# Graph attention and expert layer on one core: queries and keys laid out in pairs of heads, and the start of the program reordered

## The chip, the cores and the metric

The kernel runs on one core of a Trainium2 chip. The metric is the device time of one execution in microseconds (us), lower is better. Engines: TensorE (PE; its weight loads are PEld), VectorE (DVE), ScalarE (ACT), GpSimd (POOL) and SyncE (SP, here only a DMA queue). The engines run their own streams in order and meet at semaphores that the kernel sets by hand.

## The reference, cut to what matters

```
x = x + gnn(layernorm(x), h_neigh, adj)        # x 512x128, adj 512x512 of 0/1
x = x + ffn(layernorm(x))
gnn: msg = h_neigh + E[adj]; q = h@Wq.T+bq, k = msg@Wk.T+bk, v = msg@Wv.T+bv   # 8 heads of 16
     scores = q.k/4, masked where adj == 0; softmax; out = (attn@v)@Wo.T + bo
ffn: logits = x@Wr+br; the two largest of 8 experts with their softmax weights
     per expert: gelu((xn*g_e+b_e)@W1[e] + b1[e]) @ W2[e] + b2[e]; weighted sum   # 128 -> 512 -> 128
```

Only entries with adj = 1 count in the softmax, so `msg` is computed once as `h_neigh + E[1]`.

## The kernel before, in words

The 512 tokens are two halves of 256 (`TOK`), a half two tiles of 128 (`HT`). The 8 heads are two groups of 4 (`G`); a half with a group is a unit (`NU` = 4 units). Nothing is scheduled by a tool: each engine's order is written out in its block.

**Start.** The first half of x is normalised on DVE (`first_norm`, L847; `first_norm_b`, L859), with the reciprocal root from POOL (L285). PE transposes it (`transpose_xn1`, L365), projects keys (L400) and queries (`project_q`, L375). ACT writes the rounded part of keys and queries (L734, L736) and DVE the rest of each (L897, L867), so that matmuls of the fast four-byte type keep the accuracy: `q_part`, `k_part`.

**Picks.** `pick(n)` (L406) multiplies these parts with 0/1 matrices and so places, for a pair of heads, the rows in one PSUM bank, 64 rows a head. ACT's `head(n, a)` (L740) copies each head's 64 rows apart, so that every head starts at partition 0 of `QA` and `KA`. Rows 64 to 95 of both (`KROWS` = 96) are filled by POOL (`rest_rows`, L277): zeros in `QA`, ones in `KA`; two of those rows of `QA` later get the negative row maxima by a DMA of SP (L243), so that a matmul over 96 rows subtracts the maximum.

**Scores, first pass.** `score(n)` (L431) is one matmul 96x128 by 96x512 into one of two banks; DVE's `maximum(n)` (L906) adds the mask and takes the row maximum. There are 32. After 4, 8, 16, 24 and 32 of them `negative_maxima` (L918), `transpose_maxima` (L450), ACT's `maxima` (L753) and the DMA bring the maxima into `QA`.

**Scores, second pass.** `transposed_scores(n)` (L466), 32 of them: a bf16 matmul of the transposed mask (L483), two 96-row matmuls of `KA` and `QA` (L486), three banks in turn (`X_BANK`); ACT takes the exponential (L773). `weighted_values(q)` (L490), 8 of them, multiplies with V into two banks in turn (`O_BANK`), four heads side by side in 32 columns of the array each. The loop from L640 sets PE's order: one `transposed_scores`, one or two `score`, and now and then another piece. V is projected in two halves (`project_v`, L386: after score 7 and after the second transposed score), the second half of the queries after the first transposed score.

**Masks.** `maskb` is 0 or -1e9 in bf16: DVE computes the first half after the query rest (L903), POOL the second (L309). PE transposes them (`transpose_masks`, L594), ACT copies (L750).

**Experts.** 64 steps of `hidden` (L563), gelu on ACT (L822) and `expert_out` (L578), with DVE adding (L1033).

## Time and profile before

| | |
|---|---|
| median of 3 runs | 122.09 us (122.03 to 123.68) |
| the profiled execution, first to last instruction | 120.1 us |
| what lies around it (median less span) | 2.0 us |
| busy PE, PEld, DVE, ACT, POOL | 111.4, 90.4, 79.9, 74.3, 34.9 us |
| start of the first row maximum on DVE | 16.9 us |
| first transposed score on PE | 25.6 us |
| first expert matmul on PE | 60.6 us |

The profile gives one time of its own for the profiled execution, its span. Busy PE does not mean PE at its peak: matmuls are pipelined and a matmul's length in a row overlaps the next one's. What a matmul costs in a full stream is the distance between the starts of neighbouring rows.

### The profile page before, as it was taken

The numbers are of one execution on the slowest core, as the hardware profiler recorded it, in microseconds if no ns is written. First come the engines' busy times: TensorE is split into PE (matmuls) and PEld (weight loads), VectorE is DVE, ScalarE is ACT, GpSimd is POOL, SyncE is SP. The second block draws the span as 40 slices with busy tenths as digits, with TensorE's granted clock in tenths as the row PEclk, the third lists the DMA queues.
The fourth block names the chain that finished last, engine by engine and source line by source line (L and its number), as shares of the span: only waits on it lengthen the run. The fifth ranks groups of instructions, "written<-read, shape, count | busy, mean of one in ns | idle before, by whom it ended". The sixth has DMA issues, their size and how long they took to land.

```text
span 120.1 us, 2443 instructions
## 1 busy us (share of the span) xinstructions
PE 111.4 (93%) x846; PEld 90.4 (75%) x846; DVE 79.9 (67%) x265; ACT 74.3 (62%) x160; POOL 34.9 (29%) x45
## 2 busy tenths in 40 slices
PE   6649868989999999999999999999999999999992
PEld 2224555657667566766779999999899999999991
DVE  6783998976955887515795866976977555552221
ACT  2323268954898968758689857665635655565540
POOL 5555999932121244004024413902000000000000
PEclk9975699999999999999999999999999999999999
DMA  2999500236032005050000000000000100000001
GB/s 64 298 374 358 224 0 0 26 6 176 4 94 84 3 16 167 0 152 26 0 5 0 0 0 5 3 0 0 5 0 3 44 0 5 0 0 0 5 0 44
DMA packets 8427, 6.58 MB, mean 55 GB/s; under 512 B 629, under 2 KB 6864, under 8 KB 8416
## 3 DMA queue, kind: packets, MB, share of 16 engines
q1 hardware_dynamic: 7312, 5.89, 15.6%
q0 software_dynamic: 160, 0.08, 1.4%
q10 hardware_dynamic: 944, 0.46, 1.3%
q8 instruction: 7, 0.11, 0.4%
q14 instruction: 4, 0.03, 0.1%
HBM read 6.13 MB, written 0.26 MB: 53 GB/s over the span
## 4 chain that ended last, share of the span: by engine, by line
PE 79%; DVE 9%; ACT 4%; DMA 3%; POOL 1%; issue 1%; DVEq 0%; ACTq 0%; POOLq 0%
PE bank L588 22%; PE bank L574 7%; PE bank L575 6%; PE bank L576 6%; PE bank L501 6%; PE bank L446 6%; PE bank L483 6%; PE bank L486 5%; DMA x_sb<-in_x_dram 3%; DVE maskb L903 2%; ACT KA L745 2%; PE bank L400 2%; DVE junk L914 2%; DVE xn L862 2%; PE bank L710 1%; PE bank L391 1%
## 5 line engine op out<-in xcount | busy, mean ns | idle before, releaser
L822 ACT ACTIVATE PT<-bank,cols 128x256 f32<-128x256 f32 x64 | 30.1, 476 | 19.0 <-PE bank L576 19.0
L588 PE MATMUL bank<-w_sb,PT 128*128 128x128 f32 x240 | 36.5, 274 | 0.0
L588 PEld LDWEIGHTS bank<-w_sb,PT 128*128 128x128 f32 x240 | 31.8, 190 | 0.0
L914 DVE CUSTOM_DVE_ANT_0 junk<-bank,maskb 128x512 bf16<-128x512 f32 x32 | 21.6, 696 | 6.1 <-PE bank L446 5.9
L574 PE MATMUL bank<-xe_part,w_part 128*128 128x256 f32 x64 | 23.3, 364 | 0.0
L773 ACT ACTIVATE PT<-bank 128x512 f32<-128x512 f32 x32 | 18.1, 596 | 5.8 <-PE bank L486 5.3
L1033 DVE SCALAR_TENSOR_TENSOR acc<-bank,wexp,acc 128x128 f32<-128x128 f32 x32 | 9.8, 346 | 14.8 <-PE bank L588 14.0
L486 PE MATMUL bank<-QA,KA 96*128 96x256 f32 x64 | 18.2, 377 | 0.0
L575 PE MATMUL bank<-xe_part,w_part 128*128 128x256 f32 x64 | 18.0, 282 | 0.0
L576 PE MATMUL bank<-xe_part,w_part 128*128 128x256 f32 x64 | 18.0, 281 | 0.0
L324 POOL TENSOR_TENSOR w_part<-w_sb,w_part 128x512 fp32r<-128x512 f32 x8 | 10.3, 1292 | 24.5 <-ACT w_part L781 24.5
L446 PE MATMUL bank<-KA,QA 96*128 96x512 f32 x32 | 13.3, 431 | 0.7 <-DVE mx L914 0.5
L486 PEld LDWEIGHTS bank<-QA,KA 96*128 96x128 f32 x64 | 12.5, 196 | 0.9
L574 PEld LDWEIGHTS bank<-xe_part,w_part 128*128 128x128 f32 x64 | 12.2, 191 | 0.9 <-issue 0.4
L483 PE MATMUL bank<-maskT,identb 128*128 128x512 bf16 x32 | 12.4, 388 | 0.0
L575 PEld LDWEIGHTS bank<-xe_part,w_part 128*128 128x128 f32 x64 | 12.3, 192 | 0.0
L576 PEld LDWEIGHTS bank<-xe_part,w_part 128*128 128x128 f32 x64 | 12.1, 189 | 0.0
L1018 DVE TENSOR_TENSOR xe_part<-xe,xe_part 128x256 fp32r<-128x256 f32 x16 | 8.9, 553 | 0.5
L501 PE MATMUL bank<-PT,Va 128*32 128x256 f32 x128 | 8.6, 385 | 0.0
L446 PEld LDWEIGHTS bank<-KA,QA 96*128 96x128 f32 x32 | 5.9, 188 | 2.6 <-DVE mx L914 1.2
L1015 DVE TENSOR_SCALAR xe<-xn2T,cols 128x256 f32<-128x256 f32 x16 | 6.6, 410 | 1.1 <-ACT xn2T L785 0.7
L483 PEld LDWEIGHTS bank<-maskT,identb 128*128 128x128 bf16 x32 | 3.2, 101 | 5.2 <-issue 3.4
(147 smaller groups left out, 155.8 us busy)
## 6 DMA issues: line engine op xcount, KB each, us to landing
w_sb<-in_L_ffn_W_dram SPq DMA_DIRECT2D x16, 256.0 KB, 4.5
adj_sb<-in_adj_dram SPq DMA_DIRECT2D x2, 512.0 KB, 5.3
hn_sb<-in_L_gnn_h_neigh_dram ACTq DMA_DIRECT2D x1, 256.0 KB, 3.9
x_sb<-in_x_dram SPq DMA_DIRECT2D x1, 128.0 KB, 3.2
x_sb<-in_x_dram ACTq DMA_DIRECT2D x1, 128.0 KB, 3.7
out_dram<-acc SPq DMA_DIRECT2D x1, 128.0 KB, 1.8
out_dram<-acc SPq DMA_DIRECT2D x2, 64.0 KB, 1.5
w_sb<-in_L_gnn_Wk_dram SPq DMA_DIRECT2D x1, 64.0 KB, 3.6
```

The source lines that it names most:

```text
L324: pool.tensor_tensor(w1_part[:, e, 1, :], w1_sb[:, e, :], w1_part[:, e, 0, :].bitcast(F32), ALU.subtract).then_inc(w1part_ready, 1)
L446: pe.matmul(bank[S_BANK[n % 2]][:], QA[:, G * g + j, t * P:(t + 1) * P], KA[:, G * g + j, :], start=True, stop=True).then_inc(s_done, 1)
L483: pe.matmul(b[:], identb[:], maskT[:, 2 * ip:2 * ip + 2, half * TOK:(half + 1) * TOK], start=True, stop=False)
L486: last = pe.matmul(b[:, k * TOK:(k + 1) * TOK], KA[:, head, i * P:(i + 1) * P], QA[:, head, half * TOK:(half + 1) * TOK], start=False, sto ...
L501: last = pe.matmul(bank[O_BANK[u % 2]][HEAD_ROWS * j:HEAD_ROWS * (j + 1), 0:TOK], Va[:, i, G * g + j, :], PT[:, (G * q + j) % NP_RING, k * ...
L574: pe.matmul(b[:, 0:TOK], w[:, 0, :], xe_part[:, z, 0, :], start=True, stop=False)
L575: pe.matmul(b[:, 0:TOK], w[:, 0, :], xe_part[:, z, 1, :], start=False, stop=False)
L576: pe.matmul(b[:, 0:TOK], w[:, 1, :], xe_part[:, z, 0, :], start=False, stop=True).then_inc(f1_done, 1)
L588: last = pe.matmul(bank[S_BANK[m % 2]][:, t * P:(t + 1) * P], hid[:, n % NH_RING, t * P:(t + 1) * P], w2_sb[:, e, c, :], start=(c == 0 and ...
L773: act.activation(PT[:, n % NP_RING, :], bank[X_BANK[n % len(X_BANK)]][:], ACT.Exp).then_inc(exp_done, 1)
L822: act.activation(hid[:, n % NH_RING, :], bank[X_BANK[(NU * NX_U + n) % len(X_BANK)]][:, 0:TOK], ACT.Gelu, bias=cols[:, C_B1 + n % HALF_E:C ...
L914: dve.tensor_tensor_reduce(out=junk[:, n % 2, :], in0=bank[S_BANK[n % 2]][:], in1=maskb[:, unit[u][0] * HT + t, :], scale=1.0, scalar=-3e3 ...
```

## The change

Heads stay in pairs: `QA` and `KA` are 128 rows by 4 pairs, head one of a pair in rows 0 to 63, head two in rows 64 to 127. In each 64 rows, 48 are the three products of the parts, and rows 48 and 49 hold the maxima. One activation copies a pair, 128x512 for keys, and adds 1.0 by a per-partition bias (`one_rows`) in the two maxima rows, so POOL's fills go. The scores are matmuls over 64 rows; in the second pass the two heads of a pair follow each other, in different 64 rows of the array and different banks. `X_BANK` is now 4 banks, `O_BANK` one.

The rest is order. SP loads the row of E in place of POOL (second in its queue) and sends two DMAs for every set of maxima. POOL builds both identities and V's constants first, then computes the two reciprocal roots; it no longer computes masks. DVE computes the first masks ahead of the key rest, the second masks ahead of the first maximum, and copies the first pair's queries itself (`first_q_ready`). ACT takes the transposed key weights from DVE, and the first mask copy follows its first pair. The whole V projection follows score 7, the second half of the queries is projected after score 6.

```diff
-        S_BANK, X_BANK, O_BANK, MISC = [0, 1], [2, 3, 4], [5, 6], 7
+        S_BANK, X_BANK, O_BANK, MISC = [0, 1], [2, 3, 4, 5], 6, 7
-        QA = sb("QA", [KROWS, H, T], F32R)
-        KA = sb("KA", [KROWS, H, N], F32R)
+        QA = sb("QA", [P, NPAIR, T], F32R)
+        KA = sb("KA", [P, NPAIR, N], F32R)
...
@@ sync @@
-                sp.dma_start(QA[MAXROW:MAXROW + PARTS, G * g + a:G * g + b, half * TOK:(half + 1) * TOK].bitcast(F32),
-                             nmaxT[0:PARTS * (b - a), m, :]).then_inc(nmax_in if m else nmax_in_first, 16)
+                for side in range(2):
+                    sp.dma_start(QA[HROWS * side + MAXROW:HROWS * side + MAXROW + PARTS, (G * g + a) // 2:(G * g + b) // 2,
+                                    half * TOK:(half + 1) * TOK].bitcast(F32),
+                                 nmaxT[side * (b - a):(side + 1) * (b - a), m, :]).then_inc(nmax_in if m else nmax_in_first, 16)
...
@@ gpsimd @@
-            rest = [0]
-            rest_rows(QA[MAXROW:KROWS, 0:G, 0:TOK], 0.0)
-            first_rstd(0)
-            rest_rows(KA[MAXROW:KROWS, 0:G, :], 1.0)
-            first_rstd(1)
...
+            for half in range(NHALF):
+                ts = slice(half * HT, (half + 1) * HT)
+                pool.wait_ge(var1_ready, half + 1)
+                pool.tensor_tensor(rstd[:, ts], var_eps[:, ts], half_pow[:, 0:HT], ALU.pow).then_inc(rstd1_ready, 1)
...
@@ tensor: score @@
-                pe.matmul(bank[S_BANK[n % 2]][:], QA[:, G * g + j, t * P:(t + 1) * P], KA[:, G * g + j, :],
+                rows_h = slice(HROWS * side, HROWS * (side + 1))
+                pe.matmul(bank[S_BANK[n % 2]][:], QA[rows_h, pair, t * P:(t + 1) * P], KA[rows_h, pair, :],
                           start=True, stop=True).then_inc(s_done, 1)
...
@@ tensor: transposed_scores(v), v = 0 to 15 @@
+                banks = [bank[X_BANK[(2 * v + side) % len(X_BANK)]] for side in range(2)]
+                for side in range(2):
+                    if v >= 2:
+                        pe.wait_ge(exp_done, 2 * v + side - len(X_BANK) + 1)
+                    pe.matmul(banks[side][:], identb[:], maskT[:, 2 * ip:2 * ip + 2, half * TOK:(half + 1) * TOK], start=True, stop=False)
                 for k in range(2):
                     i = 2 * ip + k
+                    for side in range(2):
+                        rows_h = slice(HROWS * side, HROWS * (side + 1))
+                        last = pe.matmul(banks[side][:, k * TOK:(k + 1) * TOK], KA[rows_h, pair, i * P:(i + 1) * P],
+                                         QA[rows_h, pair, half * TOK:(half + 1) * TOK], start=False, stop=(k == 1))
+                        if k == 1:
+                            last.then_inc(st_done, 1)
...
@@ scalar @@
-                act.activation((QA if what else KA)[0:MAXROW, 2 * pair + a, at],
-                               bank[PICK_BANK[n]][64 * a:64 * (a + 1), at], ACT.Copy).then_inc(heads_ready, 1)
+                if what == 0:
+                    act.wait_ge(one_rows_ready, 1)
+                    act.activation(KA[:, pair, :], bank[PICK_BANK[n]][:], ACT.Identity, bias=one_rows[:]).then_inc(heads_ready, 1)
+                else:
+                    act.activation(QA[:, pair, (what - 1) * TOK:what * TOK], bank[PICK_BANK[n]][:, 0:TOK], ACT.Copy).then_inc(heads_ready, 1)
```

VectorE between the query rest of the first half and the first row maximum (`k_part`, `q_part` the rests; `maskb` the mask; `xn` the normalised x of the second half; `junk` the scratch output of a maximum). Before:

```order
L897 SCALAR_TENSOR_TENSOR k_part<-bank,cols,k_part 128x512
L867 SCALAR_TENSOR_TENSOR q_part<-bank,cols,q_part 128x256
L903 TENSOR_SCALAR maskb<-adj_sb 128x512 x2
L862 TENSOR_SCALAR xn<-x_sb,mv,rstd 128x128 x2
L914 ISA junk,mx<-bank,maskb 128x512
```

The same place in the changed kernel:

```order
L891 TENSOR_SCALAR maskb<-adj_sb 128x512 x2
L895 SCALAR_TENSOR_TENSOR k_part<-bank,cols,k_part 128x512
L865 SCALAR_TENSOR_TENSOR q_part<-bank,cols,q_part 128x256
L900 CAST QA<-bank 128x256
L849 BN_STATS stats<-x_sb 128x6 x2
L852 BN_AGGR mv<-stats 128x2 x2
L854 TENSOR_SCALAR var_eps<-mv 128x2
L904 TENSOR_SCALAR maskb<-adj_sb 128x512 x2
L860 TENSOR_SCALAR xn<-x_sb,mv,rstd 128x128 x2
L915 ISA junk,mx<-bank,maskb 128x512
```

The first masks moved ahead of the key rest; the statistics of the second half, POOL's former masks and the copy of the first queries now stand between the query rest and the first maximum.

TensorE around the second pass (bank numbers as the kernel has them; `O_sb` a transpose of the output, `PT` the exponentials). Before:

```order
L483 MATMUL bank3<-maskT,identb 128x512
L486 MATMUL bank3<-QA,KA 128x256 x2
L446 MATMUL bank1<-KA,QA 128x512
L510 MATMUL bank7<-ident,O_sb 128x128 x2
L501 MATMUL bank6<-PT,Va 32x256 x8
L483 MATMUL bank4<-maskT,identb 128x512
L486 MATMUL bank4<-QA,KA 128x256 x2
L446 MATMUL bank0<-KA,QA 128x512
```

The changed kernel:

```order
L499 MATMUL bank6<-PT,Va 32x256 x8
L478 MATMUL bank4<-maskT,identb 128x512
L478 MATMUL bank5<-maskT,identb 128x512
L483 MATMUL bank4<-QA,KA 128x256
L483 MATMUL bank5<-QA,KA 128x256
L483 MATMUL bank4<-QA,KA 128x256
L483 MATMUL bank5<-QA,KA 128x256
L440 MATMUL bank0<-KA,QA 128x512
L440 MATMUL bank1<-KA,QA 128x512
```

Two mask matmuls stand together, then four 64-row matmuls that alternate between the two banks, then two scores.

## Rows read from the trace of the kernel before

**Rows 1.** Windows: length, busy time of each engine, granted clock, DMA share, GB/s

```profile
8.00:9.00 1.00, 1.00 (x4) 0.65 (x5) 0.61 (x4) 0.15 (x2) 0.00 (x0) 0.50 1.07 396
14.00:15.00 1.00, 0.68 (x4) 0.37 (x2) 1.00 (x2) 0.52 (x2) 0.94 (x2) 0.85 0.02 6
32.00:44.00 12.00, 11.97 (x103) 8.23 (x106) 8.57 (x27) 11.27 (x26) 3.84 (x3) 1.00 0.15 45
```

**Rows 2.** Timeline of all engines, 0 to 17 us: start, length, instruction

```profile
5.91 1.97 DVE L862 TENSOR_SCALAR xn<-x_sb,mv,rstd 128x128 f32<-128x128 f32 x2 [0.21 <-POOL rstd L285]
5.93 1.80 POOL L279 MEMSET KA<- 32x2048 f32 x1
...
8.66 0.42 DVE L892 COPY xn1T<-bank 128x256 f32<-128x256 f32 x1 [0.39 <-PE bank L370]
...
8.74 2.08 PE L400 MATMUL bank<-msgT,wT 128*128 128x512 f32 x2
...
9.00 0.48 DVE L851 BATCH_NORM_STATS2 stats<-x_sb 128x6 f32<-128x128 f32 x2
...
12.78 2.94 DVE L903 TENSOR_SCALAR maskb<-adj_sb 128x512 bf16<-128x512 int32 x2
...
13.03 1.41 PE L423 MATMUL bank<-k_part,pick_k 128*128 128x512 f32 x2
...
14.24 0.43 PE L423 MATMUL bank<-q_part,pick_q 128*128 128x256 f32 x2
...
15.64 2.16 DVE L862 TENSOR_SCALAR xn<-x_sb,mv,rstd 128x128 f32<-128x128 f32 x2
...
16.91 0.89 DVE L914 CUSTOM_DVE_ANT_0 junk<-bank,maskb 128x512 bf16<-128x512 f32 x1
```

**Rows 3.** Chain that ended last: start, length, piece

```profile
55.88 0.61 DVE xn L961 x2
...
65.10 0.44 PE bank L588 x4
```

**Rows 4.** Timeline of PE, 22 to 24 us: V projection, then a score

```profile
22.70 0.48 PE L391 MATMUL bank<-bv_row,ones_row 1*128 1x128 f32 x2
23.11 0.49 PE L390 MATMUL bank<-wT,msgT 128*128 128x128 f32 x2
23.53 0.48 PE L391 MATMUL bank<-bv_row,ones_row 1*128 1x128 f32 x2
23.94 0.73 PE L446 MATMUL bank<-KA,QA 96*128 96x512 f32 x2
```

**Rows 5.** Timeline of PE, 38 to 41 us: second pass, in full stream

```profile
38.59 0.39 PE L483 MATMUL bank<-maskT,identb 128*128 128x512 bf16 x1
38.63 0.59 PE L486 MATMUL bank<-QA,KA 96*128 96x256 f32 x2
39.06 0.40 PE L446 MATMUL bank<-KA,QA 96*128 96x512 f32 x1
39.38 1.07 PE L501 MATMUL bank<-PT,Va 128*32 128x256 f32 x16
40.39 0.39 PE L483 MATMUL bank<-maskT,identb 128*128 128x512 bf16 x1
```

**Rows 6.** Groups by form: busy, mean ns of one, idle before and its releasers

```profile
L446 PEld LDWEIGHTS bank<-KA,QA 96*128 96x128 f32 x32 | 5.9, 188 | 2.6 <-DVE mx L914 1.2 <-issue 0.5 <-ACT QA L745 0.2
L483 PEld LDWEIGHTS bank<-maskT,identb 128*128 128x128 bf16 x32 | 3.2, 101 | 5.2 <-issue 3.4 <-ACT PT L773 1.6
L773 ACT ACTIVATE PT<-bank 128x512 f32<-128x512 f32 x32 | 18.1, 596 | 5.8 <-PE bank L486 5.3
```

**Rows 7.** Timeline of PE: first and fifth transposed score, first expert matmul

```profile
25.58 0.39 PE L483 MATMUL bank<-maskT,identb 128*128 128x512 bf16 x1
...
32.39 0.38 PE L483 MATMUL bank<-maskT,identb 128*128 128x512 bf16 x1
...
60.60 0.28 PE L574 MATMUL bank<-xe_part,w_part 128*128 128x256 f32 x1
```

More of the change, by code:

```diff
@@ L57, in gnn_ffn_kernel @@
     NX_U = NIP * G
+    NV = NU * NX_U // 2
     LEAD = NS_U + 6
@@ L209, in gnn_ffn_kernel, with evacuated @@
         unit = [(half, g) for half in range(NHALF) for g in range(NG)]
[L211 to L214 removed]
+        picks = [(what, pair) for pair in range(NPAIR) for what in (0, 1)]
+        picks += [(2, pair) for pair in range(NPAIR)]
+        PICK_BANK = [5, 3, 4, 6, 5, 3, 4, 6] + [MISC] * NPAIR
+        FIRST_Q = 1
+        pick_at = {v: H + v + 1 for v in range(NPAIR - 1)}
         MAXIMA_BANK = [MISC] * NU + [S_BANK[0]]
+        def evacuated(n):
+            return max(n, 1)
         def tile_of(r):
@@ L384, in transpose_wv, with project_v @@
                 pe.transpose(bank[6][:, 0:P], w_sb[:, 2, :], ident[:]).then_inc(wv_done, 1)
-            def project_v(tiles):
+            def project_v():
                 pe.wait_ge(wvT_ready, 1)
                 pe.wait_ge(in_bv, 16)
-                for i in tiles:
-                    pe.matmul(bank[5][:, i * P:(i + 1) * P], msgT[:, i * P:(i + 1) * P], wT[:, 2, :], start=True, stop=False)
-                    last = pe.matmul(bank[5][:, i * P:(i + 1) * P], ones_row[:], bv_row[:], start=False, stop=True)
+                wait_evacuated(7)
+                for i in range(NI):
+                    pe.matmul(bank[O_BANK][:, i * P:(i + 1) * P], msgT[:, i * P:(i + 1) * P], wT[:, 2, :], start=True, stop=False)
+                    last = pe.matmul(bank[O_BANK][:, i * P:(i + 1) * P], ones_row[:], bv_row[:], start=False, stop=True)
                 last.then_inc(v_done, 1)
@@ L422, in pick @@
                         pe.wait_ge((khi_ready, kpart_ready)[part], 1)
-                    last = pe.matmul(b[:, at], pick_w[:, part, 2 * pair:2 * pair + 2, :].rearrange("p a r -> p (a r)"),
+                    last = pe.matmul(b[:, 0:at.stop - at.start], pick_w[:, part, 2 * pair:2 * pair + 2, :].rearrange("p a r -> p (a r)"),
                                      src[:, part, at], start=(part == 0), stop=(part == PARTS - 1))
                 last.then_inc(picked, 1)
-            def evacuated(n, a):
-                return 2 * (n - n % 2) + 2 * a + n % 2 + 1 if n < H else 2 * n + a + 1
+                if what == 2:
+                    misc_uses.append((heads_ready, evacuated(n)))
             def score(n):
@@ L484, in transposed_scores @@
                 for k in range(2):
                     i = 2 * ip + k
-                    last = pe.matmul(b[:, k * TOK:(k + 1) * TOK], KA[:, head, i * P:(i + 1) * P],
-                                     QA[:, head, half * TOK:(half + 1) * TOK], start=False, stop=(k == 1))
-                last.then_inc(st_done, 1)
+                    for side in range(2):
[4 more added lines that the diff above has]
+                            last.then_inc(st_done, 1)
@@ L500, in weighted_values @@
                     for j in range(G):
-                        last = pe.matmul(bank[O_BANK[u % 2]][HEAD_ROWS * j:HEAD_ROWS * (j + 1), 0:TOK],
+                        last = pe.matmul(bank[O_BANK][HEAD_ROWS * j:HEAD_ROWS * (j + 1), 0:TOK],
                                          Va[:, i, G * g + j, :], PT[:, (G * q + j) % NP_RING, k * TOK:(k + 1) * TOK],
@@ L630, in _ @@
             scored = NS_U + 3
+            pick(H)
             def transpose_rows():
@@ L756, in maxima @@
                 act.activation(nmaxT[0:rows_m, m, :], bank[MAXIMA_BANK[m]][0:rows_m, 0:TOK], ACT.Copy).then_inc(nmaxT_ready, 1)
-            for pair in range(H // 2):
-                for a in range(2):
-                    head(2 * pair, a)
-                    head(2 * pair + 1, a)
-                if pair == 2:
-                    maxima(0)
+            heads(0)
+            masks(0)
+            heads(2)
+            heads(3)
+            heads(4)
+            heads(5)
             act.wait_ge(xT_done, 2)
             act.activation(xn1T[:, TOK:T], bank[MISC][:, 0:TOK], ACT.Copy).then_inc(xn1T_ready, 1)
-            masks(0)
+            maxima(0)
+            heads(6)
+            heads(7)
+            act.wait_ge(q_done, 2)
+            act.activation(q_part[:, 0, TOK:T], bank[MISC][:, 0:TOK], ACT.Identity, bias=cols[:, C_BQ:C_BQ + 1]).then_inc(qhi_ready, 1)
             maxima(1)
+            act.wait_ge(v_done, 1)
+            act.wait_ge(va_const_ready, 1)
+            act.activation(Va[:, :, :, 0:DH], bank[O_BANK][:].rearrange("p (i h d) -> p i h d", i=NI, d=DH), ACT.Copy).then_inc(va_ready, 1)
+            heads(H)
             def exponential(n):
```

252 lines of the change are left out of this document (117 added, 135 removed).

## The prediction

> **What bounds the kernel now.** I read the windows first. From 32 to 44 us PE is busy 11.97 of 12 us and ACT 11.27 [rows 1], and the rows of PE then follow each other without a gap [rows 5]: from about 32 us on PE sets the time. The first 17 us are another matter: there the time goes down one thread that passes from engine to engine [rows 2]. Normalising takes DVE 1.97 us, only then PE transposes and, at 8.74 us, projects the keys, at half clock (0.50 [rows 1]); the picks come at 13.03, DVE makes masks for 2.94 us and normalises the second half for 2.16, and the first row maximum starts at 16.91. Between 17 and 32 us DVE's 18 maxima and PE's small pieces share the pace; the fifth transposed score starts at 32.39, the first expert matmul at 60.60 [rows 7]. From there the experts take 59.5 us of the 120.1. The change leaves their matmuls alone, so it can win only before 60.6 us. I work against the profiled span, 120.1 us, and add the 2.0 us by which the median of the runs, 122.09, lies above it.
>
> **Part one: up to the first maximum.** POOL's fills go. While one ran beside it (5.93, 1.80 us), DVE's two normalising instructions took 1.97 us [rows 2]; the same two instructions of the second layer norm take 0.61 with POOL idle [rows 3]. POOL now has about 3 us of memsets and selects before the reciprocal root, as its row of E goes to SP, and should be through when the variance is there at 4.9 us. So the normalised half is ready at 6.5 in place of 7.9: 1.4 us saved. The Trainium skill, SBUF — State Buffer, section on the shared port pair, has GpSimd and a two-port DVE instruction exclude each other; by it the late one waits for the whole memset, and the pair of rows (5.91 with 1.97 beside 5.93 with 1.80) agrees.
>
> The key projection then starts at 7.35 (8.74 less 1.4); its weights, now copied by ACT after `msgT`, are there by 7.3 (6.96 and 0.27 for the copy). From the key projection to the pick it was 4.29 us at half clock (8.74 to 13.03). Two ends: at half clock all through, the pick starts at 11.6; if the clock rises at once, ACT's key copy and DVE's key rest bind (0.7 and 0.75 us behind the projection) and it ends near 10.5. PE has less idle time ahead of the key projection than before, so I expect the clock back somewhere before the picks: 11.2. Both picks take 1.64 us at half clock (13.03 to 14.24, 0.43 more), about 0.9 at full; take 1.0. The first masks now lie beside the projections and cost nothing, if `adj` is in by then: it is asked for at 2.8 us and took up to 5.8 to land, 8.6, against a key rest at 10 or later.
>
> New between the picks and the first maximum stand on DVE the copy of the first queries, 0.42 as its like L892 [rows 2], the statistics, 0.96 (two of them in 0.48 at 9.00 [rows 2], as long again for the two small steps behind), the second masks, and 0.61 for normalising. The trace has the masks only beside POOL: 1.47 each. Alone each costs between 0.30 (a normalising instruction, a quarter as wide [rows 3]) and 0.89, the first maximum, as wide and with a second operand; I take 0.45, nearer the first, which is the same kind of instruction on the same kind of operands. Sum 11.2 + 1.0 + 0.42 + 0.96 + 0.9 + 0.61 = 15.1 us, against 16.91: 1.8 saved, with 16.6 and 14.3 as ends.
>
> **Part two: first maximum to the fifth transposed score.** Before, 15.5 us (16.91 to 32.39). Written out in the same way for the new order, with T as the first maximum: four maxima and their negation to T+3.2; maxima 4 and 5 to T+4.5; then DVE must wait for the second query part, since PE projects it after score 6 (T+4.2) and ACT takes it behind the copies of the last pair, T+5.65; that is a new wait of 1.1 us, with maxima 6 and 7 queued behind it. PE meanwhile does the whole V projection, eight pieces of 0.41 (23.11, 23.53, 23.94 [rows 4]), T+5.2 to T+8.5, and score 8 stands behind it: DVE, through at T+7.95, waits again. Score 10 and a pick end at T+10.2, where the first pair of transposed scores starts: near 25.3, where it was 25.58, but with 2.3 us more done (half of V, a query projection, a pick). Scores 11 to 17 then go at DVE's 0.61 each, and the third pair starts at T+16.0, 0.5 us more than before. The two DMAs for a set of maxima cost nothing: the second set is ready at T+9.75 and wanted at T+13. Result: 31.1 against 32.39, **1.3 saved**. ACT's copies are halved in number, but in this stretch they end before DVE asks.
>
> **Part three: the second pass.** Before, PE needs 28.2 us from 32.39 to 60.60, and the starts account for it: 28 transposed scores at 0.47, 14 scores at 0.235 (38.59, 39.06, next 39.30), seven weighted values at 1.09 (39.30 to 40.39), and 4 us of single pieces. A pair with two scores thus costs 1.41, without scores 0.94. Now:
> - Two mask matmuls, 0.47, as before.
> - A change between 128-row and 64-row matmuls. The nearest row is V's: each piece of 128 rows and of one row takes 0.41, where the same two passes without change take 0.22 (four in 0.44 [rows 3]), so a change costs 0.19. Of this 0.09 is a four-byte weight load no longer hidden (188 against 101 ns for the bf16 one [rows 6]); back to the bf16 mask it is then 0.10 to 0.11. Together 0.30 per pair, 0.19 where weighted values follow, which pay their own change already. Nothing to 0.4 are its ends. The Trainium skill, TensorEngine Tiling (Array Packing), Key Properties, says that a change of tiling mode drains the engine; that speaks against this change, and the 0.19 agrees.
> - Four 64-row matmuls, then two scores. If nothing overlaps: 0.47 and 0.47. If the members of a pair run side by side in their own rows, and their loads too: 0.235 and 0.21. No row shows this for rows; for columns it is shown: 16 passes of `weighted_values` (4 heads side by side) take 1.01 us, where 16 such passes one by one, at 0.22 (twice the elements of those in [rows 3], which take 0.11), would take 3.5 us [rows 5]. Between the ends lies the case that the matmuls overlap but the loads, 0.09 each, queue: 0.38 for the four, 0.66 with the scores.
>
> With loads that queue a pair costs 1.43 or 1.15; overlapping fully 1.22 or 1.00; not at all 1.66 or 1.24. For the seven pairs with and seven without scores that are left, less 0.8 (the seven that end in weighted values) and 0.5 (two picks done earlier): **+0.4, -2.2 and +2.6 us**. I take the middle of the first two, -0.9, since the column rows show near-complete overlap but with loads of a quarter of the size.
>
> The one `O_BANK` costs nothing: `weighted_values` of the next unit comes two pairs after ACT's copy. The last weighted values need both exponentials of the last pair, 2 times 0.6 (ACT [rows 6]), while PE has only two expert steps of 0.36 to do: +0.3. The fourth `X_BANK` gives little, PE did not wait there.
>
> Sum: -1.3 - 0.9 + 0.3 = -1.9; 118.2 us of span, **120.2 us**. A measurement of this kernel can tell about 2% from no change, 2.4 us here, so this alone would read as same.
>
> **The rivals.**
> 1. *Full overlap, and the clock back early.* For it speaks the column packing; against it that the weight loads are four-byte and long. It gives -1.3 - 0.7 - 2.2 + 0.3 = -3.9, 118.2 us. The Trainium skill, TensorEngine Tiling, Theoretical Speedup, gives up to twofold for a contraction of 64 or less; by that rule alone it would be this rival.
> 2. *No overlap in rows, only the changes of mode.* PE then pays 0.30 more for 14 pairs; the place is the second pass, where PE has no slack, and it decides as soon as the four matmuls take over 0.45 us. -1.3 + 2.6 + 0.3 = +1.6: 123.7 us, slower than before. For it: a pair's matmuls share one output column range, unlike those of the columns that the trace shows.
> 3. *The start gives nothing.* The clock stays at half until 14 us as before (0.85 in the window 14 to 15 [rows 1]) and DVE's added work takes the rest: first maximum at 16.6, the fifth score's place at 32.6; with queued loads +0.2 + 0.4 + 0.3: 123.0 us.
>
> **How the numbers follow.** Forecast 0.45, its own range 118.9 to 121.5; rival 1 0.27; rival 2 0.16; rival 3 0.12. Faster by over 2% means under 119.65: rival 1 nearly whole and a third of the forecast's, 0.40. Slower by over 2%, over 124.5, only where rival 2 meets a late start: 0.09. The rest 0.51. The range leaves out rival 2's upper part and gains beyond rival 1 (a change of mode cheaper than 0.19): 117.0 to 123.8.
>
> **What would show it.** The normalising of the first half at 0.6 us and the first maximum near 15.1; an idle DVE of about 1 us ahead of the second query rest and again ahead of score 8's maximum; the first of the 64-row matmuls near 25.5. In the second pass the distance from a mask pair to the next without scores: 1.0 (full), 1.15 (loads queue), 1.24 (none). The experts from first to last matmul as long as before. The forecast is wrong if the pair distance is above 1.2, if the first maximum comes after 16 us, or if the expert stretch changes by over 1 us.

## The result: 135.5 us, slower

The changed kernel takes 135.47 us (median of 4 runs, 133.86 to 136.62) against 122.11. The ratio is 1.1032, 95% interval [1.0934, 1.1129]. The forecast of 120.2 us and its range of 117.0 to 123.8 were wrong, and none of the three rivals is what happened. The profiled execution is the slowest of the four runs; the ratio is from the other three, whose spans are 132.0 to 133.7 us at the same mean granted clock (0.87 to 0.88).

The profiled execution has a span of 134.8 us, 14.7 more than before. The clock row of its page (40 slices of 3.4 us, tenths of full speed) shows the place of the loss; the windows behind it give the figures.

```profile
PEclk9999955555555559999999999999999999999999
```

```profile
14.00:17.00 3.00, 2.08 (x8) 1.03 (x7) 2.50 (x8) 1.14 (x3) 2.48 (x6) 0.97 0.45 42
17.00:34.00 17.00, 16.73 (x41) 8.82 (x41) 6.82 (x23) 3.96 (x10) 1.69 (x4) 0.50 0.03 2
34.00:51.00 17.00, 15.42 (x64) 7.22 (x65) 6.40 (x21) 6.32 (x12) 1.27 (x1) 0.50 0.22 63
52.00:75.00 23.00, 22.62 (x195) 10.70 (x196) 14.19 (x56) 15.89 (x35) 5.25 (x5) 1.00 0.16 48
```

The granted clock, the third figure from the end, is 0.50 (1.2 GHz) from 17 to 51 us and 1.00 (2.4 GHz) after that. Before, the same windows of 17 us stand at 1.00. PE is busy nearly all the time at the low clock, and so its pieces take between 1.8 times and twice as long. The rows of PE show it, at half clock and just before it:

```profile
15.38 0.50 PE L440 MATMUL bank<-KA,QA 64*128 64x512 f32 x1 [0.92 <-DVE mx L915]
...
24.39 0.80 PE L382 MATMUL bank<-wT,msgT 128*128 128x128 f32 x2
25.12 0.79 PE L383 MATMUL bank<-bv_row,ones_row 1*128 1x128 f32 x2
25.84 0.80 PE L382 MATMUL bank<-wT,msgT 128*128 128x128 f32 x2
...
33.08 1.08 PE L478 MATMUL bank<-maskT,identb 128*128 128x512 bf16 x2
...
43.55 1.06 PE L478 MATMUL bank<-maskT,identb 128*128 128x512 bf16 x2
```

A piece of V's projection follows the other at 0.72 us, where it was 0.41 [rows 4]; the two masks of a pair take 1.00 us (33.08 to 34.08), where they take 0.53 at full clock (54.28 to 54.81 below). The first pair of transposed scores starts at 33.08 (first score before: 25.58), the third at 43.55 (fifth score: 32.39) [rows 7]. Other engines starve. In the costliest groups of instructions the idle time of the maxima and of the exponentials, behind the bar, is put down to PE:

```profile
L915 DVE CUSTOM_DVE_ANT_0 junk<-bank,maskb 128x512 bf16<-128x512 f32 x32 | 21.0, 689 | 20.4 <-PE bank L440 20.2
...
L779 ACT ACTIVATE PT<-bank 128x512 f32<-128x512 f32 x32 | 17.7, 595 | 14.6 <-PE bank L483 14.4
```

The start on DVE, in contrast, is as forecast or better:

```profile
5.72 0.60 DVE L860 TENSOR_SCALAR xn<-x_sb,mv,rstd 128x128 f32<-128x128 f32 x2
...
7.44 0.75 DVE L891 TENSOR_SCALAR maskb<-adj_sb 128x512 bf16<-128x512 int32 x2
...
13.11 0.75 DVE L904 TENSOR_SCALAR maskb<-adj_sb 128x512 bf16<-128x512 int32 x2
...
14.64 0.68 DVE L915 CUSTOM_DVE_ANT_0 junk<-bank,maskb 128x512 bf16<-128x512 f32 x1
```

Normalising takes 0.60 in place of 1.97 us, and the first maximum starts at 14.64, 2.3 us ahead of before. Once the clock is back, the second pass shows what the pair layout costs at full speed:

```profile
54.28 0.60 PE L478 MATMUL bank<-maskT,identb 128*128 128x512 bf16 x2
54.81 0.50 PE L483 MATMUL bank<-QA,KA 64*128 64x256 f32 x4
55.15 0.40 PE L440 MATMUL bank<-KA,QA 64*128 64x512 f32 x2
55.48 0.38 PE L450 MATMUL bank<-ident,nmax_part 128*8 128x128 f32 x2
55.70 0.59 PE L478 MATMUL bank<-maskT,identb 128*128 128x512 bf16 x2
56.23 0.50 PE L483 MATMUL bank<-QA,KA 64*128 64x256 f32 x4
56.57 0.89 PE L440 MATMUL bank<-KA,QA 64*128 64x512 f32 x2
57.38 0.44 PE L508 MATMUL bank<-ident,O_sb 128*128 128x128 f32 x2
...
66.68 0.60 PE L478 MATMUL bank<-maskT,identb 128*128 128x512 bf16 x2
67.22 0.50 PE L483 MATMUL bank<-QA,KA 64*128 64x256 f32 x4
67.65 0.71 PE L523 MATMUL bank<-wT,o_natT 128*128 128x128 f32 x4
...
75.22 0.39 PE L572 MATMUL bank<-xe_part,w_part 128*128 128x256 f32 x1
```

A pair without scores takes 0.97 (66.68 to 67.65), one with two scores 1.20 (54.28 to 55.48), but the next one 1.68 (55.70 to 57.38).

Where the 14.7 us went, by starts in both traces: to the first maximum -2.3; from there to the point where 12 pairs, 10 scores and 6 weighted values are left (37.65 before, 51.59 after) +16.2; from that point to the first expert matmul 23.6 against 22.95, +0.7, though the kernel before has one more pick of 0.23 us in that stretch; experts 59.6 against 59.5, +0.1. Nearly all of it lies in the 34 us at half clock.

### The profile page after: what moved, and what is told of

It is laid out like the page before. It is cut to its first block, busy times and chain, and to the rows that moved or that the text cites. A ratio compares the mean times of both kernels' runs of the same rounds, so it can differ in the third digit from the quotient of the medians.

```text
span 134.8 us, 2429 instructions
## 1 busy us (share of the span) xinstructions
PE 127.4 (94%) x846; PEld 89.8 (67%) x846; DVE 75.9 (56%) x268; ACT 70.0 (52%) x148; POOL 22.7 (17%) x37
## 4 chain that ended last, share of the span: by engine, by line
PE 85%; DVE 7%; DMA 2%; POOL 2%; issue 1%; ACT 1%; POOLq 0%
PE bank L586 19%; PE bank L440 9%; PE bank L572 6%; PE bank L478 6%; PE bank L499 6%; PE bank L573 5%; PE bank L574 5%; PE bank L422 5%; PE bank L483 5%; DVE junk L915 3%; DMA x_sb<-in_x_dram 2%; PE bank L382 2%; PE bank L383 2%; PE bank L367 1%; PE bank L392 1%
## 5 line engine op out<-in xcount | busy, mean ns | idle before, releaser
L915 DVE CUSTOM_DVE_ANT_0 junk<-bank,maskb 128x512 bf16<-128x512 f32 x32 | 21.0, 689 | 20.4 <-PE bank L440 20.2
L779 ACT ACTIVATE PT<-bank 128x512 f32<-128x512 f32 x32 | 17.7, 595 | 14.6 <-PE bank L483 14.4
L440 PE MATMUL bank<-KA,QA 64*128 64x512 f32 x32 | 15.2, 617 | 3.0 <-DVE mx L915 2.8
L440 PEld LDWEIGHTS bank<-KA,QA 64*128 64x128 f32 x32 | 5.9, 237 | 9.9 <-DVE mx L915 7.0
L478 PE MATMUL bank<-maskT,identb 128*128 128x512 bf16 x32 | 11.4, 444 | 0.0
L483 PEld LDWEIGHTS bank<-QA,KA 64*128 64x128 f32 x64 | 5.6, 215 | 8.4 <-issue 8.4
L499 PE MATMUL bank<-PT,Va 128*32 128x256 f32 x128 | 9.4, 416 | 0.3 <-ACT PT L779 0.3
L483 PE MATMUL bank<-QA,KA 64*128 64x256 f32 x64 | 9.1, 368 | 0.0
L754 ACT ACTIVATE nmaxT<-bank 8x256 f32<-8x256 f32 (+1 forms) x5 | 1.8, 367 | 12.6 <-PE bank L450 12.6
## 6 DMA issues: line engine op xcount, KB each, us to landing
x_sb<-in_x_dram SPq DMA_DIRECT2D x1, 128.0 KB, 3.1
x_sb<-in_x_dram ACTq DMA_DIRECT2D x1, 128.0 KB, 3.6
out_dram<-acc SPq DMA_DIRECT2D x1, 128.0 KB, 1.8
```

Source lines behind the costliest of these rows:

```text
L440: pe.matmul(bank[S_BANK[n % 2]][:], QA[rows_h, pair, t * P:(t + 1) * P], KA[rows_h, pair, :], start=True, stop=True).then_inc(s_done, 1)
L478: pe.matmul(banks[side][:], identb[:], maskT[:, 2 * ip:2 * ip + 2, half * TOK:(half + 1) * TOK], start=True, stop=False)
L483: last = pe.matmul(banks[side][:, k * TOK:(k + 1) * TOK], KA[rows_h, pair, i * P:(i + 1) * P], QA[rows_h, pair, half * TOK:(half + 1) * TO ...
L499: last = pe.matmul(bank[O_BANK][HEAD_ROWS * j:HEAD_ROWS * (j + 1), 0:TOK], Va[:, i, G * g + j, :], PT[:, (G * q + j) % NP_RING, k * TOK:(k ...
L779: act.activation(PT[:, n % NP_RING, :], bank[X_BANK[n % len(X_BANK)]][:], ACT.Exp).then_inc(exp_done, 1)
L915: dve.tensor_tensor_reduce(out=junk[:, n % 2, :], in0=bank[S_BANK[n % 2]][:], in1=maskb[:, unit[u][0] * HT + t, :], scale=1.0, scalar=-3e3 ...
```

## The experiments

```diff
-                pe.matmul(bank[S_BANK[n % 2]][:], QA[rows_h, pair, t * P:(t + 1) * P], KA[rows_h, pair, :],
+                pe.matmul(bank[S_BANK[n % 2]][:], QA[:, pair, t * P:(t + 1) * P], KA[:, pair, :],
```

> The changed kernel, but each of the 32 first-pass scores is one matmul over all 128 rows of its pair (so the maximum is that of the sum of two heads' scores: this part of the computation is changed). Same instructions, same waits, same columns; no change of mode between the picks and the scores. Theory R (matmuls over 64 rows of the array, and the changes of mode around them, keep the granted clock at half): the clock stays at full between 17 and 50 us or comes back soon, and the time is 119 to 124 us. Theory G (the clock falls because PE waits 0.9 us for the first maximum at 14.5 us and stays down because of waits for DVE): nothing changes, 133 to 136 us. Theory V (the eight alternating pieces of the V projection keep the clock down): the clock is down up to about 36 us and back after, 127 to 131 us.

**a3_second128**, the same edit in `transposed_scores` alone, the first pass stays at 64 rows.

> The changed kernel, but the 64 matmuls of the second pass run over all 128 rows of their pair (each head's transposed scores are then the sum of the pair's: this part of the computation is changed); the first pass keeps its 64 rows. Theory R: the first pass still drops the clock near 17 us, but it comes back once the second pass is under way, between 36 and 48 us; without overlap of a pair's two heads each of the later pairs costs 0.1 to 0.2 us more at full clock; 127 to 135 us. Theory G: as the changed kernel or up to 3 us above, 134 to 138 us.

Both kernels leave a part of the computation out, as said, and stand for the time alone. Measured: a2_first128 123.56 us, ratio 1.0059 [0.9953, 1.0165]; a3_second128 132.21, ratio 1.0699 [1.0588, 1.0809]. The clock rows of the two pages, a2_first128 first:

```profile
PEclk9999859959999999999999999999999999999999
```

```profile
PEclk9999965555557999999999999999999999999999
```

One line of the first pass gives 12 us back. The pieces of V and PE's waits are still there (1.52 us ahead of the third score), so theories V and G fall as the main cause. But the clock falls in a2_first128 too. It is the way back that differs. Its rows:

```profile
14.12 0.50 PE L440 MATMUL bank<-KA,QA 128*128 128x512 f32 x1 [1.52 <-DVE mx L915]
```

```profile
16.00:18.00 2.00, 2.00 (x8) 1.71 (x8) 1.79 (x7) 0.94 (x3) 0.60 (x2) 0.52 0.16 9
18.00:20.00 2.00, 1.68 (x10) 1.02 (x8) 0.70 (x2) 1.23 (x4) 1.10 (x3) 1.00 0.00 0
```

Behind that wait it stands at 0.50 from 14.5 to 17.9 us, and once more from 24.7 to 28.1: two stretches of 3.4 us, against one of 34 in the changed kernel. In a3_second128, with the first pass in 64 rows, the clock falls at nearly the same place as in the changed kernel (17 us) and comes back at 41 rather than 51 us, so the second pass only lengthens the low stretch. In a2_first128 the second pass ran in 64-row pairs at full clock from 30 us on.

### The kernel before, with 64 or 65 rows

**b1_first64**, the kernel before and its order, scores without the rows that hold the maxima (those are zero there in the first pass):

```diff
-                pe.matmul(bank[S_BANK[n % 2]][:], QA[:, G * g + j, t * P:(t + 1) * P], KA[:, G * g + j, :],
+                pe.matmul(bank[S_BANK[n % 2]][:], QA[0:MAXROW, G * g + j, t * P:(t + 1) * P], KA[0:MAXROW, G * g + j, :],
```

> The kernel before, but its 32 first-pass scores are matmuls over rows 0 to 63 in place of 0 to 95; the rows left out hold zeros there, so nothing else changes. Theory R: the granted clock now falls to half in the first pass, as in the changed kernel, 126 to 134 us. Theory G or V: the same waits and the same V pieces as before, so the clock stays at full; only the changes of mode, 0.1 to 0.2 us each, are added, 122 to 125 us.

**b2_first65**, the same with `0:MAXROW + 1`: one row more, and the matmul is in the 128-row form again. The starts on PE bear this out: at full clock the pick behind a score starts 0.23 us after it with 65 rows (17.06 to 17.29) and 0.24 with 96 (17.06 to 17.30 in the kernel before), but 0.43 with 64 (13.54 to 13.97 in the changed kernel).

> The kernel before, but its first-pass scores run over rows 0 to 64, one row more than in the run with 64, which puts them back into the form for 128 rows; row 64 of the queries is zero or already paid for by the maxima, so nothing else changes. Theory R1 (what lowers the clock is the 64-row form of the array and the change of form around every score): the clock stays as in the kernel before, 121.5 to 123.5 us. Theory R2 (what lowers it is the smaller number of rows at work, 64 of 128 in place of 96): the clock falls as with 64 rows, 130 us or more.

Measured: 140.68 us (136.05 to 142.89) with 64 rows; with 65 rows 123.62, ratio 1.0011 [0.9919, 1.0103]. Windows from 17 to 34 us, 64 rows first:

```profile
17.00:34.00 17.00, 17.00 (x37) 8.28 (x36) 8.47 (x27) 7.31 (x16) 8.46 (x12) 0.50 0.10 5
```

```profile
17.00:34.00 17.00, 15.86 (x69) 10.54 (x69) 12.98 (x44) 11.27 (x25) 8.56 (x12) 0.90 0.21 37
```

The same order, the same columns, one row fewer: the clock goes from 0.90 to 0.50. So it is the form, not the rows in use and not the order of the changed kernel. PE's wait ahead of the masks, 2.32 us in b2_first65 and 2.01 in b1_first64, is in both.

What the form does is narrower than "it makes the clock fall", though. In b1_first64 the clock stands at 0.50 from 15.8 us on, and the first 64-row matmul starts at 16.61:

```profile
15.76 0.92 PE L604 MATMUL bank<-identb,maskb 128*128 128x128 bf16 x8 [2.01 <-DVE maskb L903]
16.61 0.79 PE L446 MATMUL bank<-KA,QA 64*128 64x512 f32 x1
```

This fall, behind 2 us of idle PE, is not the work of the form. What is different is that the clock then stays low for 37.6 us, where the falls of a2_first128 and b2_first65 (25.5 to 29.0) last 3.4 and 3.5.

### Filling the gaps

**a1_filler** puts 13 bf16 matmuls of 512 columns between scores 3 to 8 of the changed kernel, **a7_filler_more** 10 more around score 11 and the first pair.

```diff
+                if n == 2:
+                    pe.wait_ge(maskT_ready, 1)
+                    filler(3)
+                if n > 2:
+                    filler(2)
```

> The changed kernel with 13 matmuls more, 128x512 bf16 over 128 rows into a bank nobody reads: three ahead of the third score, two ahead of each of the fourth to eighth. They stand where PE waited for DVE; at full clock they cost up to 0.21 us each, 2.8 us if nothing hides them. Theory R: they keep the activity up while the first eight scores run, so the clock falls later, if at all; 119 to 130 us, faster than the changed kernel though it does more. Theory G: they also close the waits, same direction; if the clock then falls after the last of them, where V's pieces alternate, theory V is the one left.

> The changed kernel, all its 64-row scores kept, with the 13 extra matmuls of the run before and 10 more: two behind the eleventh score and two ahead of each of the four scores of the first pair of transposed scores, where the clock fell in the run with 13. Theory R: the activity that the 64-row scores lack is made up, so the clock falls later or not at all: 119 to 129 us. If it falls at the same place, 27 us, the extra matmuls have to stand ahead of V's pieces: 131 to 134 us.

a1_filler: 132.46 us, ratio 1.0809 [1.0723, 1.0896]. The fall comes at 27 us, 10 later, and half clock lasts 20.5 us. So the fillers delay the fall, but do not prevent it; they also shorten PE's wait ahead of the third score from 0.92 to 0.26 us, and which of the two delays it is open. a7_filler_more: 136.03 (131.81 to 137.0): the clock falls at the same 27 us and stays at half for 24. The expectation for that case, 131 to 134, holds for its fastest run alone, which is as fast as a1_filler (131.79 to 133.09); more filler did not help.

**a6_128_filler** has the first pass over 128 rows, 11 fillers, and V's four projections ahead of its four bias pieces.

> The changed kernel with first-pass scores over the pair's 128 rows (the maximum subtracted is that of the sum of two heads' scores), six matmuls more ahead of the third score and one ahead of each of the next five, and V's four projections ahead of its four bias pieces, so that the form changes twice there and not eight times. Theory R: without 64-row scores and with the pieces of one row gathered, the clock stays at full from 11 us on, 118.5 to 121.5 us. If the clock still falls after V's projection as in the run with 128 rows alone: 121.5 to 124 us.

121.6 us, ratio 0.9888 [0.9808, 0.9968], which is no change by the measure of 2%; clock 1.00 throughout. The kernel does not compute the reference's result and stands for the time alone. It is the run that prices the rest of the forecast at full clock. Its first and third pair and the first expert matmul on PE:

```profile
24.68 0.60 PE L481 MATMUL bank<-maskT,identb 128*128 128x512 bf16 x2
...
31.45 0.59 PE L481 MATMUL bank<-maskT,identb 128*128 128x512 bf16 x2
...
60.94 0.39 PE L575 MATMUL bank<-xe_part,w_part 128*128 128x256 f32 x1
```

The third pair starts at 31.45, where the forecast had 31.1, but from there to the experts it takes 29.5 us, where the forecast had 27.3 (28.2 less 0.9; its +0.3 lies behind the first expert matmul) and the kernel before has 28.2 [rows 7].

### The matmul itself, or the change of form

**b5_tiny64** keeps the scores of the kernel before and puts a matmul of 8 columns in the 64-row form ahead of each; **b6_tiny128** the same in the 128-row form.

```diff
+                pe.matmul(bank[S_BANK[n % 2]][:, 0:8], QA[0:MAXROW, G * g + j, t * P:(t + 1) * P], KA[0:MAXROW, G * g + j, 0:8],
+                          start=True, stop=True)
```

> The kernel before with a matmul of 8 columns in the 64-row form ahead of each of the 32 first-pass scores, which themselves stay in the 128-row form (96 rows in use). Same result. Theory F (any matmul in the 64-row form, or the change of form around it, lowers the granted clock): the clock is at 0.50 for well over 10 us after 16 us, and the time is 130 to 141. Theory S (it is the columns that stream in the 64-row form): the scores stream in the 128-row form as before, the clock stays as in the kernel before, and the time is 122 plus 32 changes of form and small matmuls (about 32 x 0.2 = 6 us at most, of which the wait for the maxima hides most): 122 to 126.

> The same, with the 8-column matmuls in the 128-row form. Same result. The control: by both theories the clock as in the kernel before, 122 to 125; what the tiny matmuls cost of themselves is read here.

b5_tiny64: 149.21 us (143.17 to 152.98). b6_tiny128: 127.98, but in two groups: 124.3 and 124.5 at a mean clock of 1.0 and 0.986, 131.4 and 133.2 at 0.91. Windows, b5_tiny64 first:

```profile
17.00:34.00 17.00, 17.00 (x46) 10.84 (x45) 8.26 (x27) 7.31 (x16) 8.43 (x12) 0.53 0.10 5
```

```profile
17.00:34.00 17.00, 16.55 (x93) 12.48 (x91) 13.81 (x46) 11.96 (x26) 9.35 (x13) 1.00 0.22 37
```

Eight columns in the other form are enough, while the 512 columns behind them stay as they were. The forecast of 122 to 126 for "it is the streamed columns" falls. The control is not clean: with small matmuls of the same form two of four runs show a lower clock too, though less low. Fastest against fastest it is 143.17 against 124.28.

**c4_tiny32** takes 32 rows (`QA[0:32]`, `KA[0:32]`); **c3_tiny_few** is b5_tiny64 ahead of every fourth score only.

> b5_tiny64 with the 8-column matmuls over 32 rows, in the 32-row form, 32 of them. Theory C: any change of form does it, 140 to 153 as b5_tiny64. Theory M (something of the 64-row form alone): as b6_tiny128, 124 to 133.

> b5_tiny64 with the 8-column matmul in the 64-row form ahead of every fourth score only: 8 in place of 32. If the loss goes by the number of changes: 122 to 127. If a few are enough: the clock at 0.50 for over 20 us, 132 or more.

c4_tiny32: 147.55 us (136.62 to 148.48), like b5_tiny64: the loss is not particular to 64 rows. c3_tiny_few: 128.25 (124.06 to 133.57), with mean clocks from 0.909 to 1.0. Its runs spread like those of the control b6_tiny128 (124.28 to 133.23), so a price of eight such matmuls is not shown.

**c1_pick64** and **c2_pick64** take changes of form away instead. A pick's 0/1 matrix is zero outside the 64 rows of its pair's features, so the pick can be made over those rows alone, and scores and picks then share the 64-row form (c1 on b1_first64, c2 on the changed kernel):

```diff
+                    rows_p = slice(64 * (pair // 2), 64 * (pair // 2) + 64)
-                    last = pe.matmul(b[:, at], pick_w[:, part, 2 * pair:2 * pair + 2, :].rearrange("p a r -> p (a r)"),
-                                     src[:, part, at], start=(part == 0), stop=(part == PARTS - 1))
+                    last = pe.matmul(b[:, at], pick_w[rows_p, part, 2 * pair:2 * pair + 2, :].rearrange("p a r -> p (a r)"),
+                                     src[rows_p, part, at], start=(part == 0), stop=(part == PARTS - 1))
```

> b1_first64 (the kernel before with scores over rows 0 to 63), and each pick over the 64 rows that hold its pair's features, in place of 128; the rest of the pick matrix is zero, so the result is the same. Scores and picks are then all in the 64-row form. Theory C (the changes of form take the clock): few are left (transposes, V, the query projection), the clock stays high and the time is 121 to 128. Theory M (the 64-row matmuls themselves): more of them than in b1_first64, the clock is at 0.50 for 35 us or more, 136 to 145.

> The same on the changed kernel: its scores are in the 64-row form already, its picks now too. Theory C: the clock at half for a much shorter time than the 34 us of the changed kernel, 121 to 128. Theory M: 134 to 138, as the changed kernel.

c1_pick64: 137.65 us, ratio 1.1198 [1.1119, 1.1277]; c2_pick64: 131.67, 1.0613 [1.0515, 1.0711]. PE around the fall of the clock in c1_pick64, and the windows across it and from 17 to 34 us:

```profile
15.90 0.61 PE L605 MATMUL bank<-identb,maskb 128*128 128x128 bf16 x8 [2.45 <-DVE maskb L904]
16.44 0.49 PE L447 MATMUL bank<-KA,QA 64*128 64x512 f32 x1
16.78 0.62 PE L424 MATMUL bank<-k_part,pick_k 64*128 64x512 f32 x2
```

```profile
17.00:18.00 1.00, 0.94 (x6) 0.64 (x5) 1.00 (x4) 0.57 (x2) 0.90 (x2) 1.00 0.00 0
18.00:19.00 1.00, 1.00 (x4) 0.71 (x4) 0.78 (x3) 0.98 (x4) 1.00 (x1) 0.54 0.00 0
```

```profile
17.00:34.00 17.00, 16.94 (x51) 9.96 (x49) 10.32 (x34) 8.88 (x19) 8.60 (x12) 0.53 0.22 37
```

From 16.44 us to the fall at 18.0 PE does scores and picks of 64 rows alone, with one change of form, and up to 20.9 no other follows. So a change around every score is not needed for the fall. From 28.8 us on, where the transposed scores begin, each of them brings changes again, and the clock comes back at 48.8. Whether fewer changes help is open: c2_pick64 is some 4 us faster than the changed kernel (129.93 to 132.84 against 133.86 to 136.62), but the runs of c1_pick64 (136.97 to 138.96) lie inside the range of b1_first64 (136.05 to 142.89). b5_tiny64 and c4_tiny32 in turn lose the clock with hardly any columns in the short form. Each of the two goes with a long low clock where the other is small. By what rule the chip grants its clock is not settled here.

### The order alone

**b3_order96** keeps the layout of before, its 96 rows and all 32 single transposed scores, and takes only the start of the change: the row of E on SP, both identities and the constants of the first group ahead of POOL's root, the other fills behind points where DVE is past its normalising, the first masks ahead of the key rest. The second masks stay on POOL.

```diff
+            rest_rows(QA[MAXROW:KROWS, 0:G, 0:TOK], 0.0)
+            rest_rows(KA[MAXROW:KROWS, 0:G, :], 1.0)
+            first_rstd(0)
+            pool.wait_ge(xn1_ready, 1)
+            rest_rows(KA[MAXROW:KROWS, G:H, :], 1.0)
+            pool.wait_ge(maskb_ready, HT)
+            rest_rows(QA[MAXROW:KROWS, G:H, 0:TOK], 0.0)
+            first_rstd(1)
```

> The kernel before, with its 96-row heads, but with the reordered start: E's row loaded by SP, both identities and the first group's fills ahead of the reciprocal root, the other fills behind waits that keep them away from DVE's normalising, and the first masks ahead of the key rest. The order part of the change, without the pairs. If the early gain seen in the changed kernel (first row maximum 2.3 us earlier) comes from the order and lasts: first maximum near 13 to 14 us, 118.5 to 120.5 us. If the later stretch gives it back because ACT's copies of single heads or PE bind there: 120.5 to 122.5 us. If the denser DVE stretch alone lowers the clock: 124 us or more.

118.11 us (117.78 to 119.13), ratio 0.9617 [0.9545, 0.969], clock 1.0; a little better than the best case expected (118.5). DVE's rows:

```profile
5.96 0.61 DVE L864 TENSOR_SCALAR xn<-x_sb,mv,rstd 128x128 f32<-128x128 f32 x2 [0.20 <-POOL rstd L288]
...
7.68 1.41 DVE L897 TENSOR_SCALAR maskb<-adj_sb 128x512 bf16<-128x512 int32 x2
...
13.51 0.69 DVE L916 CUSTOM_DVE_ANT_0 junk<-bank,maskb 128x512 bf16<-128x512 f32 x1 [1.45 <-PE bank L448]
```

The first maximum starts 3.4 us earlier than before (16.91), and even 1.1 earlier than in the changed kernel, which puts the second masks and the copy of the first queries ahead of it.

**b8_order64** adds the 64-row scores of b1_first64 to this.

> The reordered start on the layout of before (b3_order96), with the first-pass scores over rows 0 to 63 in the 64-row form. Same result. Theory (the 64-row form of the first pass takes the clock, whatever the order of the start): the clock falls to 0.50 near 15 to 17 us and stays there for 25 us or more, time 128 to 138. Rival (the early order of before, with its idle stretch, was part of it): clock at full as in b3_order96, time 118 to 120.

132.0 us (129.78 to 132.25): the clock falls at 23 us, later than the expectation's 15 to 17, and stays at half for 20 us, less than the 25 expected. The good start does not protect; the form costs 12 us (fastest against fastest) to 14 us (the medians) on top of it.

**b7_order_vbias** is b3_order96 with fewer changes of form in V: one one-row matmul of 256 columns for each two tiles comes first, the projections are added on it.

```diff
+                pe.matmul(bank[5][:, lo * P:hi * P], ones_row[:], bv_row[:].unsqueeze(1).to_broadcast([1, hi - lo, P]),
+                          start=True, stop=False)
                 for i in tiles:
-                    pe.matmul(bank[5][:, i * P:(i + 1) * P], msgT[:, i * P:(i + 1) * P], wT[:, 2, :], start=True, stop=False)
-                    last = pe.matmul(bank[5][:, i * P:(i + 1) * P], ones_row[:], bv_row[:], start=False, stop=True)
+                    last = pe.matmul(bank[5][:, i * P:(i + 1) * P], msgT[:, i * P:(i + 1) * P], wT[:, 2, :], start=False,
+                                     stop=(i == hi - 1))
```

> b3_order96 with V's bias put into the bank first, one one-row matmul for each two tiles, and the projections added on it: fewer changes of form. Same result. Expected 117.3 to 118.3 against 118.1 for b3_order96: at most 0.8 us of changes of form and one-row matmuls go. If that stretch waits for other engines, no change.

116.98 us (116.97 to 117.01), ratio 0.9546 [0.948, 0.9613], the fastest of all and just below the expected 117.3 to 118.3. PE's rows, one half of V:

```profile
17.95 0.69 PE L392 MATMUL bank<-bv_row,ones_row 1*128 1x256 f32 x2
18.58 0.71 PE L395 MATMUL bank<-wT,msgT 128*128 128x128 f32 x4
19.05 0.71 PE L451 MATMUL bank<-KA,QA 96*128 96x512 f32 x2
```

From 17.95 to 19.05 it takes 1.10 us; in b3_order96 the same half took 1.56 (18.52 to 20.08). Both halves save 0.9 us, a little more than the expected 0.8.

## Why the prediction was wrong

**What bounds the kernel now: right as far as it went.** It read the clock of the first 17 us and took 1.00 after that as given. The sentence that failed is the one that left the clock to the start: the sum for the first and second pass was made at full clock, and the rivals knew it only as "back early" or "half until 14 us". None asked what the 64-row matmuls do to it, though that was the change's main novelty for PE.

**Part one: right in its time.** First maximum 14.64 (15.1 forecast, 16.91 before). Masks alone take 0.37 us each, where I took 0.45; the normalising 0.60, as forecast. The clock is less clear: the granted clock reads 1.00 in every window from 0 to 16 us, yet the key projection's two matmuls took 2.07 us (from 7.19), as long as at 0.50 before (2.08). In a2_first128, with the same reading, they took 1.12. The first picks took 0.81 in place of 1.41.

**Part two: wrong on the chip, near at full clock, in part by luck.** The third pair came at 43.55 in place of 31.1. The step that failed is that the V pieces and scores cost what they had cost before; at 0.50 they cost 0.72 in place of 0.41. DVE's waits grew with it: 2.83 us ahead of the second query rest and 4.41 ahead of score 8's maximum, where the forecast had about 1. With the clock held (a6_128_filler) the third pair came at 31.45, but errors cancel in that. It came 16.7 us after its first maximum (14.77), where the forecast had 16.0, and this although V's projection in the order of that run is shorter than the forecast's eight pieces, 3.3 us; 11 fillers stand on the other side of the balance:

```profile
20.74 1.05 PE L382 MATMUL bank<-wT,msgT 128*128 128x128 f32 x8
21.73 1.15 PE L385 MATMUL bank<-bv_row,ones_row 1*128 1x128 f32 x8
22.81 0.73 PE L443 MATMUL bank<-KA,QA 128*128 128x512 f32 x2
```

There V's projection takes 2.07 us.

**Part three: the overlap right, the bound and the sum not.** The members of a pair do overlap, and their loads too: 0.97 and 1.20 us, against 1.00 and 1.22 of the full case. The Trainium skill, TensorEngine Tiling (Array Packing), Theoretical Speedup, gives up to twofold for contractions of 64 or less; the trace agrees, as two scores add 0.23 us to a pair (1.20 less 0.97), where one alone took 0.235. Yet the full case was to bring 2.2 us over 14 pairs, and the last 12, the only ones at full clock, lost 0.7, for two reasons. A pair without scores was 0.94 before, and full overlap wins nothing there: besides its masks (0.47) it takes 0.50, half of it two streams side by side (0.235) and the rest the changes of form. And where two scores follow each other, the next two wait for DVE, whose maxima start 0.61 us apart. DVE around the scores of 56.57:

```profile
55.58 0.69 DVE L915 CUSTOM_DVE_ANT_0 junk<-bank,maskb 128x512 bf16<-128x512 f32 x1 [0.66 <-PE bank L440]
56.20 0.69 DVE L915 CUSTOM_DVE_ANT_0 junk<-bank,maskb 128x512 bf16<-128x512 f32 x1
```

The second of these two scores needs the bank that DVE reads from 56.20 to 56.89, and so the two last 0.89 us in place of 0.40. The five pairs with scores in that stretch took 1.68, 1.20, 1.68, 1.20 and 1.90, in sum 7.7 us, against five times 1.41 before. The step that failed is that PE alone sets the time there; and the 0.8 us credited to pairs that end in weighted values is not in the trace (0.96 us from 68.20 to 69.16, against 0.97). The sum for queued loads is a little off too: its terms give +0.3, not +0.4.

**The end: +0.3, measured 0.27** as PE's wait for ACT ahead of the last weighted values. From the first expert matmul to the end it was 59.6 us against 59.5.

**Rival 3's premise** (the start gives nothing) was false, rival 2's (no overlap) too. Rival 1's overlap held and its start nearly (first maximum 14.64, its own 14.4), and its time, 118.2, missed by 17 us, as the clock did not stay. The Trainium skill, TensorEngine Tiling (Array Packing), Key Properties, says that a change of mode drains the engine; I priced this as 0.19 us for a change, and the trace agrees at full clock (a V piece 0.41 us, 20.10 to 23.39 for eight in a2_first128). But b5_tiny64 shows a larger price: 32 more small matmuls with their changes took 21 us in its fastest run and 27 by the median, not the 6 that 0.19 each gives.

## What to carry to other kernels

Before moving small matmuls in a PE-bound kernel to a form of fewer rows, ask for the clock first: put a single such form into the old kernel and read the granted clock. Overlap between halves of the array is worth little where the consumers, here DVE at one maximum per 0.61 us, pace the stretch. When a change mixes a new layout with a new order, run the order alone: here it held 4 us that the layout had buried.

## What the runs showed of the hardware

- In every kernel with its first pass in the 64-row form the granted clock stood at 0.50 for one stretch of 20 to 38 us (the profiled runs), although PE was busy for 91 to 100% of it; the mean clock of each of their runs is 0.85 to 0.95. In b2_first65 and a2_first128, with 65 and 128 rows, the low stretches last 3.4 to 3.5 us in the profiled runs, and the mean clocks of all their runs are 0.93 to 0.99. The busy share of PE does not tell the clock.
- The fall itself is not tied to the form: in b1_first64 it comes at 15.8 us, before the first 64-row matmul, and in a2_first128 at 14.5 us with none in the program so far, both behind a wait of PE of 1.5 to 2 us. b2_first65 had such a wait (2.32 us) and no fall behind it.
- With a matmul of 8 columns in a 64- or 32-row form ahead of each full score the clock stood at 0.50 for 51 and 41 us (medians 149.2 and 147.6 us, against 128.0 for the same matmul in the full form; fastest runs 143.2 and 136.6 against 124.3).
- The same 64-row matmuls did not pull the clock down again in the second pass, where bf16 mask matmuls and weighted values lie between them (1.00 from 52 to 75 us). With the second pass in 128 rows the clock was back 10 us earlier (41 in place of 51 us).
- Pairs in different 64 rows and different banks overlap with four-byte operands, loads included: 0.97 and 1.20 us for a pair, where 1.15 and 1.43 were worked out for loads that queue.
- A mask of 128x512 on DVE takes 0.37 us alone and 0.7 to 1.5 beside a POOL instruction.
- b7_order_vbias, with fewer changes of form than b3_order96, was also the steadiest kernel: four runs within 0.04 us.
- The granted clock of a window can read 1.00 while matmuls have the length of half clock: two of the key projection took 2.07 us so in the changed kernel, and 1.12 in a2_first128.
